# Weighted blocks turned by DMA transposes in eight pieces, two blocks of adjacency parked in DRAM

**Profiler page.** How to read it: one execution, slowest core, us unless ns; L and a number is a source line. 1 busy time by engine, 2 the same in 40 slices (tenths; PEclk the granted TensorE clock), 3 DMA queues, 4 the chain that set the end, 5 groups by cost and what they waited for, 6 DMA issues and landing times.

```text
span 1661.4 us, 35863 instructions
## 1 busy us (share of the span) xinstructions
PE 1473.8 (89%) x9672; PEld 890.4 (54%) x9673; DVE 979.3 (59%) x2971; ACT 757.3 (46%) x2012; POOL 169.9 (10%) x711
## 2 busy tenths in 40 slices
PE   0677899999998998898746999999999999999996
PEld 0432556656566666666434455555555555555553
DVE  2666789889888988888675777322222222223444
ACT  0367889889888988887743111111111111110000
POOL 1322222222211111111100000000000000000000
PEclk9999999999999999999877999999999999999998
DMA  3000000000000000000013100111111101112112
GB/s 101 1 1 1 1 2 1 2 2 1 2 2 2 2 1 2 2 2 1 1 54 113 32 23 23 34 34 34 34 34 34 30 22 33 34 51 96 34 34 94
DMA packets 28768, 41.74 MB, mean 25 GB/s; under 512 B 1695, under 2 KB 27539, under 8 KB 28470
## 3 DMA queue, kind: packets, MB, share of 16 engines
q1 hardware_dynamic: 28598, 39.98, 7.5%
HBM read 30.21 MB, written 9.77 MB: 24 GB/s over the span
## 4 chain that ended last, share of the span: by engine, by line
PE 74%; DVE 11%; issue 7%; ACT 3%; DVEq 1%; DMA 1%; POOLq 1%; SPq 1%; ACTq 0%; POOL 0%
PE ps L1026 39%; PE ps L941 10%; PE ps L1000 5%; PE ps L918 5%; PE ps L915 5%; PE ps L921 5%; PE ps L931 4%; DVE h L724 2%; DVE lo_rows L710 2%; DVE key_rows L712 1%; DMA wgt_raw<-in_edge_weight 1%; ACT lo_rows L491 1%; ACT wadj L503 1%; DVE lo_rows L716 1%; PE ps L437 1%
## 5 line engine op out<-in xcount | busy, mean ns | idle before, releaser
L1026 PE MATMUL ps<-adj,xs 128*128 128x448 f16 x3500 | 677.5, 354 | 12.4 <-DVE xs L783 12.4
L1026 PEld LDWEIGHTS ps<-adj,xs 128*128 128x128 f16 x3500 | 343.7, 98 | 324.9 <-issue 16.5
L915 PE MATMUL ps<-key_rows,lo_rows 128*128 128x400 f16 x666 | 228.3, 343 | 47.6 <-DVE key_rows L712 44.9
L585 ACT ACTIVATE hT<-x0T 128x448 f16<-128x448 f32 x70 | 40.4, 577 | 488.6 <-DVE x0T L834 488.6
L491 ACT ACTIVATE lo_rows<-lo_rows,scal 128x128 f16<-128x128 f16 x666 | 239.0, 400 | 43.8 <-DVE lo_rows L710 43.2
L941 PE MATMUL ps<-y,wadjT 128*128 (+1 forms) x1875 | 241.9, 276 | 8.5 <-ACT wadjT L515 6.9
L918 PE MATMUL ps<-key_rows,lo_rows 128*128 128x400 f16 x666 | 228.6, 343 | 5.3 <-ACT lo_rows L491 4.3
L921 PE MATMUL ps<-key_rows,lo_rows 128*128 128x400 f16 x666 | 228.4, 343 | 1.0
L832 DVE TENSOR_TENSOR mean<-ps,inv 128x448 f32<-128x448 f32 x70 | 43.7, 625 | 310.4 <-PE ps L1026 306.2
L724 DVE TENSOR_TENSOR h<-ps,h 128x512 f32<-128x512 f32 (+1 forms) x325 | 203.5, 660 | 16.3 <-PE ps L941 15.7
L941 PEld LDWEIGHTS ps<-y,wadjT 128*128 128x128 f16 x1875 | 178.9, 99 | 60.3 <-ACT wadjT L515 14.7
(11 more groups left out here) (122 smaller groups left out, 948.7 us busy)
## 6 DMA issues: line engine op xcount, KB each, us to landing
x0T<-x0T_scratch SPq DMA_DIRECT2D x35, 448.0 KB, 3.8
inv<-inv_scratch SPq DMA_DIRECT2D x28, 224.0 KB, 3.8
x_scratch<-h SPq DMA_DIRECT2D x5, 640.0 KB, 2.9
x0T_scratch<-x0T_ring SPq DMA_DIRECT2D x25, 128.0 KB, 2.1
h<-x_scratch SPq DMA_DIRECT2D x1, 3200.0 KB, 10.1
h<-in_x SPq DMA_DIRECT2D x1, 3072.0 KB
result<-h SPq DMA_DIRECT2D x4, 384.0 KB
result<-h SPq DMA_DIRECT2D x3, 512.0 KB
```

The lines of the kernel that those rows point to most:

```text
L915: nc.tensor.matmul(ps[:, CNT + side, 0:NB * WIN], lo_rows[s][:, q, 0, :], keys, start=first, stop=True, skip_group_check=True)
L1026: last = nc.tensor.matmul(ps[:, AGG + n % 2 * 2 + k, 0:GW], xs[:, layer % 2, b, c, k * P:(k + 1) * P], adj[:, g * GH:(g + 1) * GH, b, :], ...
```

**Old kernel.**

| | us |
|---|---|
| median of 3 runs | 1660.83 |
| profiled execution, its own time | 1663.19 |
| its span | 1661.4 |
| TensorE matmuls busy | 1473.8 (89%) |
| VectorE busy | 979.3 (59%) |
| ScalarE busy | 757.3 (46%) |
| GpSimd busy | 169.9 (10%) |
| all DMA packets, mean rate | 41.74 MB, 25 GB/s |

**Task.**

```python
# N = 3125 nodes of 256 features, E = 50000 edges sorted by dst, _layernorm over the features
x = _layernorm(x + (segment_sum(edge_weight[:, None] * x[dst], src, N) @ L0_W.T + L0_b))
x0 = out = x
for _ in range(5):                       # one layer of mean aggregation, same W each time
    agg = segment_sum(out[src], dst, N) / max(deg, 1)
    out = relu((0.1 * x0 + 0.9 * agg) @ L1_W)
return _layernorm(x + out)
```

**Modification.** Each weighted block, high and low half together, is turned by eight DMA transposes on the SyncE queue into four SBUF slots (`wadjT`), pieces of 4, 3, 3, ... node blocks, once all its windows are copied. TensorE multiplies one piece behind each window of the next block, the last two behind the first two windows of the block after that. The sums use four PSUM banks in place of two. TensorE's transposes and ScalarE's copies of them go. The second `wadj` buffer lies where the first two blocks of `adj` would, so those two are first put in the places of blocks 19 and 20, stored to DRAM, and read back after the last transposes. All blocks but the last are now turned while later windows are built. The last block has four windows in place of eight, and the last product takes 64 rows. The edge lists load as 96 rows, then 1, then the rest, where it was 97 and the rest.

```diff
-    BLOCK, WBLOCK, YBLOCK = NB * P * 2, 2 * NB * P * 2, 2 * D * 2
-    LAG = (adj_end - adj_start - WBLOCK) // BLOCK - 1
-    wadj1_start = adj_end - WBLOCK
...
+    AWAY = 19
+    assert adj_start + (AWAY + 2) * BLOCK <= y_start
+    NWU = -(-N // WIN)
+    assert WPB == 8 and NB % 2 == 1 and NWU % 2 == 0 and (NB - 1) * WPB < NWU <= (NB - 1) * WPB + WPB // 2
+
+    PIECES = [range(0, 4)] + [range(i, i + 3) for i in range(4, NB, 3)]
+    SLOTS = 4
+    assert PIECES[-1][-1] == NB - 1 and len(PIECES) == WPB == 2 * SLOTS
...
-    wadjT, o = place("wadjT", (P, 2, 2, 2, P), F16, o)
...
+    wadjT = []
+    for i in range(2):
+        t, o = place(f"wadjT{i}", (P, len(PIECES[i]), 2, P), F16, o)
+        wadjT.append(t)
...
-    CNT, WGT, TRB, L0B = 0, 2, (4, 7), 5
+    CNT, WGT, L0B = 0, 2, 4
...
-    PAIRS = [range(0,1),range(1,3),range(3,5),range(5,7),range(7,9),range(9,11),range(11,13),range(0)]
-    trh = [ps[:, bank, :].bitcast(F16).rearrange("p (s h c) -> p s h c", s=4, h=2)[:, 0:2] for bank in TRB]
+
+    PAIRS = [[q for q in range(NPAIR) if min(2 * q + 1, NB - 1) in blocks] for blocks in PIECES]
...
-                full = (NR - 1) * ROW
-                sp.dma_start(raw[0:NR - 1, :], given[0:full].rearrange("(r e) -> r e", e=ROW)).then_inc(edges_in, 16)
-                sp.dma_start(raw[NR - 1:NR, 0:REST], given[full:E].rearrange("(r e) -> r e", r=1)).then_inc(edges_in, 16)
+                even, full = (NR - 1) // 16 * 16, NR - 1
+                for r0, r1 in ((0, even), (even, full)):
+                    sp.dma_start(raw[r0:r1, :], given[r0 * ROW:r1 * ROW].rearrange("(r e) -> r e", e=ROW)).then_inc(edges_in, 16)
+                sp.dma_start(raw[full:NR, 0:REST], given[full * ROW:E].rearrange("(r e) -> r e", r=1)).then_inc(edges_in, 16)
...
+            sp.sem_inc(wadj_free, BIAS[wadj_free])
+            for d in range(NB):
+                sp.wait_ge(wgt_copied, count(wgt_copied, min((d + 1) * WPB, NWU)))
+                if d == 1:
+                    sp.wait_ge(cnt_copied, count(cnt_copied, 2 * WPB))
+                    sp.dma_start(adj_dram, adj[:, 2 * AWAY:2 * AWAY + 4].rearrange("p h b c -> p (h b c)")).then_inc(adj_spilled, 16)
+                for p, blocks in enumerate(PIECES):
+
+                    used = d * NB + PIECES[p - SLOTS][-1] + 1 - (0 if p >= SLOTS else NB)
+                    if used > 0:
+                        sp.wait_ge(l0_done, count(l0_done, used))
+                    sp.dma_start_transpose(
+                        wadjT[p % SLOTS][:, 0:len(blocks)].rearrange("p b h c -> p (b h) c"),
+                        wadj[d % 2][:, blocks[0]:blocks[-1] + 1].rearrange("p b h c -> p (b h c)"),
+                    ).then_inc(wadjT_ready[p % SLOTS], 16)
+                if d < NB - 1:
+                    for i in range(SLOTS):
+                        sp.wait_ge(wadjT_ready[i], 32 * (d + 1))
+                    sp.sem_inc(wadj_free, 1)
+            sp.wait_ge(adj_spilled, 16)
+            sp.dma_start(adj[:, 0:4].rearrange("p h b c -> p (h b c)"), adj_dram).then_inc(adj_back, 16)
...
+            block_windows(NB - 1, NWU - (NB - 1) * WPB)
...
-            def copy_pair(d, q):
-                n = min(2, NB - 2 * q)
-                act.wait_ge(wadj_turned, count(wadj_turned, d * NPAIR + q + 1))
-
-                act.wait_ge(l0_done, count(l0_done, d * NPAIR + max(q - 1, 0)))
-                nc.scalar.activation(wadjT[:, q % 2, 0:n], trh[q % 2][:, 0:n], ACT.Copy).then_inc(wadjT_copied, 1)
-
-            def block_windows(d, slot, lagging):
-                if lagging:
-
-                    act.wait_ge(l0_done, count(l0_done, (d - 1) * NPAIR))
+            def block_windows(d, place_, slot, n):
                 windows = load_block(act, regs, d)
-                for k in range(0, WPB, 2):
-                    for side, window in ((0, windows[k]), (1, windows[k + 1])):
-                        pair = d * (WPB // 2) + k // 2
-                        if lagging:
-
-                            copy_window(d, slot, (k + side) * WIN, pair, side, window[0])
-                            weight_rows(pair + side, 1 - side, window)
-                        else:
-                            weight_rows(pair + side, 1 - side, window)
-
-                            copy_window(d, slot, (k + side) * WIN, pair, side, window[0])
-                        if lagging:
-                            for q in PAIRS[k + side]:
-                                copy_pair(d - 1, q)
-
+                for k in range(n):
+                    pair, side = d * (WPB // 2) + k // 2, k % 2
+                    copy_window(place_, slot, k, pair, side, windows[k][0])
+                    weight_rows(pair + side, 1 - side, windows[k])
...
-            block_windows(0, 0, False)
-            with act.Fori(0, LAG // 2) as two:
-                for s in (1, 2):
-                    block_windows(two * 2 + s, s % 2, True)
-            for q in range(NPAIR):
-                copy_pair(LAG, q)
-            with act.Fori(LAG + 1, NB) as d:
-                block_windows(d, 0, False)
-                for q in range(NPAIR):
-                    copy_pair(d, q)
+            for d in range(2):
+                block_windows(d, AWAY + d, d, WPB)
+            with act.Fori(1, NB // 2) as two:
+                for s in range(2):
+                    d = two * 2 + s
+                    wadj_place_free(d)
+                    if s == 1:
+                        act.wait_ge(adj_spilled, 16)
+                    block_windows(d, d, s, WPB)
+            wadj_place_free(NB - 1)
+            block_windows(NB - 1, NB - 1, 0, NWU - (NB - 1) * WPB)
...
-            def add_pair(d, q):
-                n = min(2, NB - 2 * q)
-                dve.wait_ge(l0_done, count(l0_done, d * NPAIR + q + 1))
-                nc.vector.tensor_tensor(out=h[:, 2 * q:2 * q + n, :],
-                                        in0=ps[:, L0B + q % 2, 0:n * D].rearrange("p (b c) -> p b c", c=D),
-                                        in1=h[:, 2 * q:2 * q + n, :], op=ALU.add).then_inc(l0_added, 1)
-
-            def block_windows(d, slot, lagging):
+            def add_piece(d, p):
+                for q in PAIRS[p]:
+                    n = min(2, NB - 2 * q)
+                    dve.wait_ge(l0_done, count(l0_done, d * NB + 2 * q + n))
+                    nc.vector.tensor_tensor(out=h[:, 2 * q:2 * q + n, :],
+                                            in0=ps[:, L0B + q % 4, 0:n * D].rearrange("p (b c) -> p b c", c=D),
+                                            in1=h[:, 2 * q:2 * q + n, :], op=ALU.add).then_inc(l0_added, 1)
+
+            def block_windows(d, slot, n, before):
                 windows = load_block(dve, regs, d)
-                for k in range(0, WPB, 2):
-                    w = d * WPB + k
-                    for side, window in ((0, windows[k]), (1, windows[k + 1])):
-
-                        onehot_steps(d * (WPB // 2) + k // 2 + side, 1 - side, window)
-                        weights_lo(w + side, slot, (k + side) * WIN, side)
-                        if lagging and k + side > 0:
-                            for q in PAIRS[k + side - 1]:
-                                add_pair(d - 1, q)
-                if lagging:
-                    for q in PAIRS[WPB - 1]:
-                        add_pair(d - 1, q)
-
+                for k in range(n):
+                    pair, side = d * (WPB // 2) + k // 2, k % 2
+                    onehot_steps(pair + side, 1 - side, windows[k])
+                    weights_lo(d * WPB + k, slot, k * WIN, side)
+
+
+                    if k >= 3 and before >= 1:
+                        add_piece(d - 1, k - 3)
+                    elif k < 3 and before >= 2:
+                        add_piece(d - 2, k + 5)
 
             onehot_steps(0, 0, load_first(dve, regs))
-            block_windows(0, 0, False)
-            with dve.Fori(0, LAG // 2) as two:
-                for s in (1, 2):
-                    block_windows(two * 2 + s, s % 2, True)
-            for q in range(NPAIR):
-                add_pair(LAG, q)
-            with dve.Fori(LAG + 1, NB) as d:
-                block_windows(d, 0, False)
-                for q in range(NPAIR):
-                    add_pair(d, q)
+            for d in range(2):
+                block_windows(d, d, WPB, d)
+            with dve.Fori(1, NB // 2) as two:
+                for s in range(2):
+                    block_windows(two * 2 + s, s, WPB, 2)
+            n = NWU - (NB - 1) * WPB
+            block_windows(NB - 1, 0, n, 2)
+            for p in range(n - 3, WPB):
+                add_piece(NB - 2, p)
+            for p in range(WPB):
+                add_piece(NB - 1, p)
...
+                        if g == 0:
+                            dve.wait_ge(adj_back, 16)
...
-            def turn_weights(d, slot, q):
-
-                pe.wait_ge(wadjT_copied, count(wadjT_copied, d * NPAIR + max(q - 1, 0)))
-                for b in range(2 * q, min(2 * q + 2, NB)):
```

(130 more changed lines are left out.)

19 lines of the change are left out of this document (10 added, 9 removed).

**Outcome.** The kernel now needs 5.2% less time.

The changed kernel takes 1575.44 us (median of four runs, 1574.99 to 1576.99) against 1663.05 us of the kernel before in the same comparison: a ratio of 0.9477, 95% interval 0.9465 to 0.9490, or 88 us less. The forecast was 1580 us. The profiled span fell from 1661.4 to 1573.4 us.

What follows compares the result with a forecast made beforehand. The prediction took VectorE as the limit of the windows once TensorE and ScalarE were relieved. From 1661 us it took 75 for the windows and 8 for the head, giving 1578, said as 1580, range 1535 to 1690.

Steps and rivals of the forecast that it cites:

- 75 us for the stage: Windows, about 60 to 850 us: forecast to take 715 us in place of 790, 75 us less.
- VectorE becomes the limit: Windows: VectorE keeps its adds, busy about 633 us, TensorE about 610, ScalarE about 480; with a tenth idle, about 700 us.
- the windows from 60 to 850 us: The stretch the forecast took as the window stage, 790 us: TensorE busy 700, ScalarE 652, VectorE 641.
- The head, 8 us: Start of kernel: edge lists land 17.5 us after the last issue; 96 rows divide evenly over 16 queues, 8 us off.
- The exposed end, 15 us: Behind the windows: only the last block's transposes and products stay exposed, some 15 us.
- The danger of slow DMA transposes: Windows: 200 pieces at 5 us each, queued, last 1,000 us and bind the windows; kernel near 1,860 us.
- The 20 us taken for a late block: Late blocks in the windows: at 20 us each, a 192 KB piece must be turned every 2.5 us.
- The rest: Outside windows and head: the adjacency's round trip through DRAM hides behind other work, and the layers don't change.

**Why the prediction was right in size and direction, and where its steps failed.**

**Time and direction: right, and the nearness partly luck.** 1580 us were forecast, 1575.4 measured, in a range of 1535 to 1690. The 88 us fell at two places. The head, up to the first window, gained 21.8 us, and the split of the edge lists into 96 rows and 1 is the cause: alone it gave 22.6 us. The window stage gained 66.0 us. Its main cause is that TensorE and ScalarE were both nearly full there (busy 568 and 536 of 617 us in the woven stretch, and without a gap on either in a window that carried two pairs of turned blocks), and the change took a load off each. In the changed kernel, TensorE's load put back costs 18.5 us, ScalarE's 20.8, and both together 33.3, of which 31 us come in the woven windows. By the traces, about 16 us more of the 66 come from turning blocks while other windows are built, and 9 us from four windows left out; these two were not run alone. About 10 us stay open. The forecast had 75 us for the stage and 8 for the head: 9 too much and 14 too little, which nearly cancel.

**"VectorE becomes the limit": wrong.** The sum took VectorE's busy time plus a tenth of idle time as the length of the window stage. With VectorE's adds halved, 66 us of its busy time gone between 165 and 736 us, the kernel took 1571.6 us, 3.8 less. With a third of TensorE's products left out as well it took 1567.6 us. What the traces show in its place is a loop through two engines: TensorE's window, ScalarE's two copies of it, ScalarE's weighted rows behind them, TensorE's next window. For a window with one step (two chunks of edges) a round takes 2.38 us in the changed kernel, and the same 2.38 us with both engines lighter. VectorE's total was near the loop's by coincidence, and so the 75 us forecast for the stage lay near the 66 measured. The order of the calls counts: with the rows made ahead of the copies and nothing else changed, the kernel took 1714.1 us, since that made a longer loop through VectorE. No run took the old loop away alone, and the gaps of about 2 us in which no engine waits for anything shown, 19.6% of the chain of waits in the woven stretch, were not changed by any run; so the loop is read from the traces, and what it costs stays open.

**What the stage was measured from.** The forecast counted the windows from 60 to 850 us. The first window's matmul of the kernel before starts at 88.5 us, so 28 us of the 790 belonged to the head, and the stage itself went from 762.1 to 696.1 us. VectorE was busy 609 us in it, not 633.

**The head, 8 us: the term was mis-sized.** The reason given, that 97 rows divide badly, was right. The early landing was worth its whole length, since all that follows hangs on it: with the edge lists loaded in 96 rows and 1, and nothing else changed, the kernel before took 1640.5 us in place of 1663.2, 22.6 less. The forecast counted only a part of the last of three lists. But the trace of before shows that the lists ahead of it had held up the queue as well: the issue of one 1.3 KB row behind the second list took 7.58 us, and so the last list was issued only at 11.85 us.

**The exposed end, 15 us: mis-sized.** Some 15 us were forecast for the last block's transposes and products behind the windows. The stretch took 26.4 us, from 736.4 to 762.8. Its first 8.5 us are not the last block's at all: seven pieces of the block before it, 63 matmuls, were still to be multiplied, six of them because the last block has only four windows to weave them into, and they waited for two landings of their own (3.19 and 2.80 us in the chain of waits). Then one landing of the last block's first piece (3.27 us) is exposed, and 75 matmuls took 14.94 us, 199 ns each, where such matmuls took 109 ns each in the kernel before (12 in 1.31 us of its chain). The granted clock was 0.50, the lower level of 1.2 GHz, from 750 us on. Ahead of it TensorE had worked in short groups with waits of 0.45 to 2.6 us between them. At 109 ns these 75 would have taken 8.2 us, so by estimate the clock cost at most 6.7; the pieces, issued 1.3 to 1.9 us apart, would have held a faster TensorE in part. In the run with both loads put back the clock stayed at 1.00 there, and the end from the last window's copy to the layernorm took 25.9 us in place of 28.8, in spite of the extra matmuls.

**The danger of slow DMA transposes: it didn't come.** A piece was feared to take 5 us, one behind the other, and so to bind the stage. It landed 2.7 us after its issue, but the pieces overlap: each held the issuing queue for 1.21 us. In the woven stretch no wait of TensorE for a piece is listed. The 20 us taken for a late block, 2.5 us a piece, stood in none of the rows quoted: before the change the late blocks with woven products took 22.4 to 24.4 us each, after it 19.5 to 25.3.

**The rest: right.** The round trip of two blocks of adjacency through DRAM cost nothing that can be seen in the total; layernorm and layers took 810.6 us against 810.8. At the seam there is a small cost: the load of the layers' weights now queues behind the transposes and the adjacency's way back and lands at 764.1 us, and ScalarE's first step of the layernorm starts 3.3 us after its first instruction, against 2.4 before.

**What to carry to other kernels.**

Don't take the engine with the highest busy share for the next limit after others are relieved: walk one round of the steady state in the timeline, from an instruction to its next instance, and see through which engines and in what order of calls it passes. A load that was taken off can be put back alone as dummy work to price it, and a load can be left out to see whether an engine is the limit; a busy share of 93% was no limit here. A load at the head on which all else hangs is worth its whole delay, 22.6 us here, so look first at how evenly its rows divide. When windows are taken away from the end of a loop, ask what work was to hide behind them.

**What the hardware showed that was not expected.**

- Three lists of 97 rows of 2 KB had landed at 29.9 us; as 96 rows and 1 row they had at 8.0 us. The Trainium skill, "DMA: Bandwidth & Descriptors", section "Why a DMA increments its semaphore by 16 and not by 1", states that a DMA uses the largest number of engines up to 16 that divides the slowest dimension of both sides; 97 is prime, so that would be one engine, and 16 for 96 rows. The traces agree: from 5 to 12 us, while only these lists were on their way, the mean busy share of the 16 DMA engines was 0.07 in the kernel before, about one engine in sixteen; in the changed kernel, with other loads close behind, it was 0.65 from 3 to 8 us.
- A DMA transpose of 192 KB occupied the issuing queue for 1.21 us and landed after 2.7 us (medians; 6.6 us at most). There were two hundred, nearly all beside the window matmuls. The Trainium skill, the same page, section "Latency and other measured facts", gives 261 GB/s for a transpose with a non-contiguous middle dimension, measured on one kernel. The densest stretch of transposes here, 745 to 750 us, moved 169 GB/s, the end of a piece of 256 KB among them. The queue issued there nearly without a pause, 1.3 us a piece, so the issue held the rate: by estimate, 192 KB every 1.21 us are 162 GB/s. Whether larger pieces reach 261 GB/s no run here shows.
- TensorE's union of busy time overstates its need when its matmuls come in short groups. With the load of 1,250 extra matmuls put back, 1,160 of them in this stretch, about 64 us of work, its busy time from 165 us to the end of the windows rose only from 528 us in 571 to 562 us in 587. In the timelines above a window's matmul is listed with 0.33 us where the next one starts 0.17 us later, so the last of each group counts a tail in which further work can run.
